# A fused decoder layer: ternary weights quantised ahead of the read gate, beta's shift as one matmul, relu and means on ScalarE, new orders

### What is the reference?

```python
def _L0_attn_ref(x, Wr, Wf, Wc, Wo, ln_scale):
    r, f, c = silu(x @ Wr), sigmoid(x @ Wf), silu(x @ Wc)
    h = scan of h[t] = f[t] * h[t-1] + (1 - f[t]) * c[t] over the sequence
    return r * rmsnorm(h, ln_scale) @ Wo

def _L0_xattn_ref(input1, input2, theta_w, ...):      # 256 rows, 512 columns
    theta_x, phi_x, g_x = theta_w @ input2, phi_w @ input1, g_w @ input1     # 128 x 512 each, plus biases
    t_x = softmax(theta_x.T @ phi_x) applied to g_x
    h = relu(normalised over (l, t) of t_x * ln_gamma + ln_beta)
    return out_w @ h + out_b + input2

def _L0_ffn_ref(x, weight, bias, ln_gamma, ln_beta):
    xn = layernorm(x, ln_gamma, ln_beta)
    w_q = clip(round(weight / (mean(abs(weight)) + 1e-5)), -1, 1)
    return xn @ w_q.T + bias

x = x + _L0_attn_ref(_layernorm(x), ...)      # x: 16 x 256 x 512, f32
x = x + _L0_xattn_ref(_layernorm(x), ctx, ...)
x = x + _L0_ffn_ref(x, ...)
```

### What does the change do?

- The mean of the absolute feed weights and the thresholds are computed between the gates instead of in the mix, and is_below and ternary move up with them: into the scan and the mix of the second batch element.
- Beta's shift: VectorE sums the quantised weights times beta over the four tiles (beta_rows, 4 passes of 128x512), and one f32 matmul with the averaging matrix adds the partitions. The 8 matmuls and the high and low parts of beta go.
- relu and the four means of the last norm (z_mean) go from VectorE to ScalarE.
- The step that adds epsilon to the variance goes for the first two norms; three constant columns in the statistics record stand for it.
- The dummies become 13 at the start and four small groups behind the arrival of the rows and their statistics (3, 3, 2, 3).
- The orders of all lists change; the forget gate of the second element comes ahead of its candidate, w_low(C, 1) ahead of stat(1, 0), and mix, theta, scores and feed are reordered.

```diff
-WARM, WARM_MORE = 24, 4
+WARM, WARM_FIRST_ROWS, WARM_ROWS, WARM_STATS, WARM_SPREAD = 13, 3, 3, 2, 3
...
+            def eps_records(b):
+                pool.memset(B[b].raw[:, :, 6:8], 0.0).then_inc(eps_done, 1)
+                pool.memset(B[b].raw[:, :, 8:9], D * EPS).then_inc(eps_done, 1)
...
-                pool.wait_ge(done[0].ve, s + 1)
-                pool.tensor_tensor(B[0].rstd[:, s:s + 1], B[0].ve[:, s:s + 1], minus_half[:, 0:1], ALU.pow).then_inc(done[0].rstd, 1)
+                pool.wait_ge(done[0].mv, s + 1)
+                pool.tensor_tensor(B[0].rstd[:, s:s + 1], B[0].mv[:, s, 1:2], minus_half[:, 0:1], ALU.pow).then_inc(done[0].rstd, 1)
...
-            def beta_rows(k):
-
-                pool.wait_ge(cols_here, 16)
-                pool.wait_ge(const_done, 5)
-                pool.tensor_scalar(beta_w[:, k * P:(k + 1) * P], avg[:, :], beta_c[:, k:k + 1], float(P), ALU.mult, ALU.mult)\
-                    .then_inc(beta_done, 1)
-
-            def beta_low():
-                pool.wait_ge(beta_hi_done, 1)
-                pool.tensor_tensor(beta_lo, beta_w[:, :], f32(beta_hi), ALU.subtract).then_inc(beta_done, 1)
-
...
+            def relu(b):
+                act.wait_ge(done[b].t_aff, 2)
+                act.activation(B[b].gt[:, :], B[b].gt[:, :], ACT.Relu).then_inc(done[b].relu, 1)
+            def z_mean(b, s):
+
+                act.wait_ge(done[b].res, ST + s + 1)
+                act.activation(B[b].mv[:, s, 0:1], B[b].z_sum[:, s:s + 1], ACT.Copy, scale=-1.0 / D).then_inc(done[b].mv, 1)
...
-            def warm_up(count, rows):
-
-                if rows:
-                    pe.wait_ge(done[0].ve, rows)
+            def warm_up(count):
                 for _ in range(count):
                     pe.matmul(theta_bank(1)[:, 0:P], avg[:, :], avg[:, :], start=True, stop=True)
+
+            def warm_rows(s, count):
+
+                pe.wait_ge(x_here[0][s], 16)
+                warm_up(count)
+
+            def warm_stats(count):
+
+                pe.wait_ge(done[0].raw, ST)
+                warm_up(count)
+
+            def warm_spread(count):
+
+                pe.wait_ge(done[0].mv, ST)
+                warm_up(count)
 
...
+                if (b, e) == (1, 2):
+                    pe.wait_ge(thr_done, 2)
...
             def mean_abs():
 
                 pe.wait_ge(abs_done, 1)
-                pe.wait_ge(done[1].r, 2)
+                pe.wait_ge(done[1].tanh_f, PAIRS)
...
                 pe.wait_ge(done[0].t_aff, 1)
-                pe.wait_ge(beta_done, KT + 1)
-                for k in range(KT):
-                    pe.wait_ge(q_done, k + 1)
-                    cut = slice(k * P, (k + 1) * P)
-                    pe.matmul(bias_sums[:, :], beta_hi[:, cut], wq[:, k, :], start=(k == 0), stop=False)
-                    mm = pe.matmul(bias_sums[:, :], beta_lo[:, cut], wq[:, k, :], start=False, stop=(k == KT - 1))
-                mm.then_inc(bias_mm, 1)
-
-
-            warm_up(WARM, 0)
-            warm_up(WARM_MORE, ST)
+                pe.wait_ge(beta_done, KT)
+                pe.matmul(bias_sums[:, :], avg[:, :], beta_w[:, :], start=True, stop=True).then_inc(bias_mm, 1)
+
+
+            warm_up(WARM)
+            warm_rows(0, WARM_FIRST_ROWS)
...
-            candidate(1, 0)
             forget_gate(1, 0)
             forget_gate(1, 1)
-            candidate(1, 1)
             forget_gate(1, 2)
             forget_gate(1, 3)
+            candidate(1, 0)
+            candidate(1, 1)
+            r_gate(0, 0)
+            r_gate(0, 1)
             candidate(1, 2)
             candidate(1, 3)
-            r_gate(0, 0)
-            r_gate(0, 1)
+            mean_abs()
             r_gate(0, 2)
             r_gate(0, 3)
             r_gate(1, 0)
+            theta(0)
             r_gate(1, 1)
             r_gate(1, 2)
+            sum_squares(0)
+            mix_upper(0, 0)
+            mix_lower(0, 0)
             r_gate(1, 3)
-            sum_squares(0)
-            theta(0)
             mix_upper(0, 1)
-            mix_upper(0, 0)
-            mean_abs()
-            mix_lower(0, 0)
             mix_lower(0, 1)
+            theta(1)
...
             beta_product()
             feed_upper(0, 0)
             attn_out(1, 0)
+            turn_z(0, 1)
             attn_out(1, 1)
-            turn_z(0, 1)
+            feed_upper(0, 1)
+            turn_z(1, 0)
             feed_lower(0, 0)
-            turn_z(1, 0)
-            feed_upper(0, 1)
+            feed_lower(0, 1)
             feed_upper(1, 0)
-            feed_lower(0, 1)
             turn_z(1, 1)
             feed_lower(1, 0)
             feed_upper(1, 1)
...
+                if ln == LN1:
+                    dve.wait_ge(eps_done, 2 * b + 2)
...
-            def var_eps(b, ln):
-                if ln == LN3:
-
-                    dve.wait_ge(done[b].sq, 2 + ST)
-                    dve.tensor_scalar(B[b].ve, B[b].z_sq, (1.0 + EPS) / D, EPS * EPS, ALU.mult, ALU.add)\
-                       .then_inc(done[b].ve, 1)
-                else:
-                    dve.wait_ge(done[b].mv, ln * ST + ST)
-                    dve.tensor_scalar(B[b].ve, B[b].mv[:, :, 1], EPS, None, ALU.add).then_inc(done[b].ve, 1)
-
-            def var_eps_first(s):
-                dve.wait_ge(done[0].mv, s + 1)
-                dve.tensor_scalar(B[0].ve[:, s:s + 1], B[0].mv[:, s, 1:2], EPS, None, ALU.add).then_inc(done[0].ve, 1)
...
+            def beta_rows(k):
+
+                dve.wait_ge(q_done, k + 1)
+                if k == 0:
+                    dve.wait_ge(done[0].low, 2)
+                    dve.tensor_scalar(beta_w[:, :], f32(wq[:, k, :]), beta_c[:, k:k + 1], None, ALU.mult).then_inc(beta_done, 1)
+                else:
+                    dve.wait_ge(beta_done, k)
+                    dve.scalar_tensor_tensor(out=beta_w[:, :], in0=f32(wq[:, k, :]), scalar=beta_c[:, k:k + 1],
+                                             in1=beta_w[:, :], op0=ALU.mult, op1=ALU.add).then_inc(beta_done, 1)
+
             def bias_sum():
+
                 dve.wait_ge(bias_mm, 1)
                 dve.wait_ge(lt_here, 16)
-                dve.tensor_tensor(bias, bias_sums[:, :], bias, ALU.add).then_inc(bias_done, 1)
+                dve.scalar_tensor_tensor(out=bias, in0=bias_sums[:, :], scalar=float(P), in1=bias, op0=ALU.mult, op1=ALU.add)\
+                   .then_inc(bias_done, 1)
...
             w_low(C, 0)
+            w_low(C, 1)
             stat(1, 0, LN1)
-            w_low(C, 1)
+            stat(1, 1, LN1)
             mean_var(1, 0, LN1)
-            stat(1, 1, LN1)
             mean_var(1, 1, LN1)
-            var_eps(1, LN1)
+            forget_pairs(0)
             norm(1, 0, LN1)
-            forget_pairs(0)
...
+            threshold()
...
+            ternary(0)
...
             t_norm(0)
-            relu(0)
             t_stats(1)
             residual_2(0, 0)
             t_square(1)
-            z_mean(0, 0)
             t_shift(1)
             norm(0, 0, LN3)
             t_var(1)
             t_gamma(1)
+            t_norm(1)
             residual_2(0, 1)
-            t_norm(1)
-            z_mean(0, 1)
-            relu(1)
             bias_sum()
             norm(0, 1, LN3)
+            residual_2(1, 0)
+            var_eps(0)
             z_low(0, 0)
-            residual_2(1, 0)
-            var_eps(0, LN3)
-            z_mean(1, 0)
             norm(1, 0, LN3)
+            residual_2(1, 1)
             z_low(0, 1)
-            residual_2(1, 1)
-            z_mean(1, 1)
             z_low(1, 0)
+            var_eps(1)
             norm(1, 1, LN3)
-            var_eps(1, LN3)
             residual_3(0, 0)
+            z_low(1, 1)
             residual_3(0, 1)
-            z_low(1, 1)
             residual_3(1, 0)
             residual_3(1, 1)
```

More of the change, by code:

```diff
@@ L116, in batch @@
             hi, lo = w_hi[SPENT[b]], w_lo[SPENT[b]]
-            small = own("small", [P, 59])
+            small = own("small", [P, 65])
             at = [0]
@@ L129, in batch @@
                 gx=own("gx", [P, KT, L]), gt=own("gt", [P, D]), fz=xn, fin=wide(r),
-                raw=cut(6 * ST).rearrange("p (s n) -> p s n", s=ST), mv=cut(2 * ST).rearrange("p (s n) -> p s n", s=ST),
+                raw=cut(9 * ST).rearrange("p (s n) -> p s n", s=ST), mv=cut(2 * ST).rearrange("p (s n) -> p s n", s=ST),
                 ve=cut(ST), rstd=cut(ST), m_ve=cut(ST), m_rstd=cut(ST), nmax=cut(KT), rsum=cut(KT), rinv=cut(KT),
@@ L142, in build @@
         raw_q = raw_b
-        below_w, beta_w = B[1].gt, B[0].gt
-        beta_hi, beta_lo = w_hi[SPENT[1]][:, 3, :], w_lo[SPENT[1]][:, 3, :]
+        below_w, beta_w = B[1].gt, B[0].plain
         bank = lambda b, n: B[b].banks[n]
@@ L170, in build @@
         bias_sums = turned_z(0, 1)
-        quant_sum = mixed(1, 1)[:, 0:1]
+        quant_sum = bank(1, 3)[:, 0:1]
         x_here = [[sem(f"x_here_{b}_{s}") for s in range(ST)] for b in range(BATCHES)]
@@ L181, in build @@
         const_done = sem("const_done")
```

(226 more changed lines are left out.)

13 lines of the change are left out of this document (2 added, 11 removed).

### Where does the old version spend its time?

One profiled execution on the slowest core, in us unless ns is written; L12 is line 12 of the kernel. 1 busy time (PEld: TensorE's weight loads), 2 busy tenths in 40 slices (PEclk: granted clock), 3 DMA queues, 4 the chain that ended last, 5 costly groups with the idle time before them and its releaser, 6 DMA issues.

```text
span 108.1 us, 1859 instructions; the slowest of 8 cores (106.2 to 108.1 us)
## 1 busy us (share of the span) xinstructions
PE 100.5 (93%) x618; PEld 84.6 (78%) x618; DVE 81.8 (76%) x230; ACT 53.5 (50%) x97; POOL 58.0 (54%) x66
## 2 busy tenths in 40 slices
PE   2998999899999999999999999999999989999950
PEld 2997899789999999998788768868847527858730
DVE  0035795965998899998999897979776479999850
ACT  5002666829077916937560006899988300727200
POOL 4022000039969999998775988991640202088700
PEclk9999999999999999999999999999999999999999
DMA  2979999989998700000000000000000000000273
GB/s 50 83 92 240 313 265 335 275 214 318 293 211 308 285 36 0 6 0 0 0 3 3 0 9 0 0 0 0 0 0 0 6 0 0 0 0 0 109 182 97
DMA packets 3465, 10.08 MB, mean 93 GB/s; under 512 B 512, under 2 KB 512, under 8 KB 3200
## 3 DMA queue, kind: packets, MB, share of 16 engines
q1 hardware_dynamic: 3456, 9.97, 34.3%
HBM read 8.92 MB, written 1.05 MB: 92 GB/s over the span
## 4 chain that ended last, share of the span: by engine, by line
PE 72%; DMA 10%; DVE 7%; SPq 6%; issue 1%; POOL 1%
DMA x<-x_dram 10%; PE tree L803 7%; SPq L206 6%; PE bank L665 5%; PE bank L661 5%; PE bank L663 5%; PE bank L729 4%; PE bank L721 4%; PE bank L723 3%; PE tree L765 3%; PE tree L754 3%; PE bank L794 3%; PE tree L844 2%; PE bank L844 2%; PE tree L665 2%; PE tree L661 2%
## 5 line engine op out<-in xcount | busy, mean ns | idle before, releaser
L975 DVE BATCH_NORM_STATS2 small<-x 128x6 f32<-128x512 f32 x8 | 5.5, 686 | 8.6 <-DMA x<-x_dram 8.5
L278 POOL TENSOR_TENSOR small<-small,minus_half 128x2 f32<-128x2 f32 x5 | 4.3, 865 | 13.9 <-DVE small L989 12.9
L635 PE MATMUL tree<-avg 128*128 128x128 f32 x56 | 8.7, 327 | 2.5 <-POOL centre L268 2.0
L635 PEld LDWEIGHTS tree<-avg 128*128 128x128 f32 x56 | 8.3, 239 | 2.7 <-POOL centre L268 2.0
L665 PE MATMUL bank<-x_lo,wr_hi 128*128 128x256 f32 x32 | 9.1, 283 | 0.0
L661 PE MATMUL bank<-x_hi,wr_hi 128*128 128x256 f32 x32 | 9.0, 282 | 0.0
L663 PE MATMUL bank<-x_hi,wr_lo 128*128 128x256 f32 x32 | 9.0, 280 | 0.0
L354 POOL TENSOR_SCALAR gt<-raw_b,thr 128x512 f32<-128x512 f32 x4 | 6.4, 1606 | 3.2 <-DVE wq L1028 3.2
L803 PE MATMUL tree<-pt,gx 128*128 128x512 f32 x16 | 7.5, 602 | 0.0
L315 POOL TENSOR_TENSOR small<-small,minus_half 128x1 f32<-128x1 f32 x2 | 1.1, 564 | 10.9 <-DVE small L1209 10.9
L347 POOL TENSOR_TENSOR r<-x,lt 128x512 f32<-128x512 f32 x4 | 5.5, 1380 | 2.7 <-DVE lt L1034 2.7
(11 more groups left out here) (210 smaller groups left out, 348.9 us busy)
## 6 DMA issues: line engine op xcount, KB each, us to landing
x<-x_dram SPq DMA_DIRECT2D x4, 256.0 KB, 9.0
raw_a<-wf_dram SPq DMA_DIRECT2D x4, 256.0 KB, 9.8
raw_b<-wc_dram SPq DMA_DIRECT2D x2, 512.0 KB, 10.7
prob<-wr_dram SPq DMA_DIRECT2D x2, 512.0 KB, 11.0
ctx<-ctx_dram SPq DMA_DIRECT2D x2, 512.0 KB, 15.5
raw_a<-wo_dram SPq DMA_DIRECT2D x2, 512.0 KB, 13.4
raw_b<-wq_dram SPq DMA_DIRECT2D x1, 1024.0 KB, 16.3
lt<-lt_dram SPq DMA_DIRECT2D x1, 1024.0 KB, 18.4
```

Source lines behind the costliest of these rows:

```text
L635: pe.matmul(theta_bank(1)[:, 0:P], avg[:, :], avg[:, :], start=True, stop=True)
L975: dve.bn_stats(B[b].raw[:, s, :], B[b].x[:, s, :]).then_inc(done[b].raw, 1)
```

### How long did it take before?

| | before |
|---|---|
| time, median of 3 runs | 109.52 us (109.3 to 110.01) |
| the profiled execution | 109.94 us, span of its slowest core 108.1 us |
| PE busy | 100.5 us (93%), 618 matmuls |
| DVE busy | 81.8 us (76%), 230 instructions |
| ACT busy | 53.5 us (50%) |
| POOL busy | 58.0 us (54%) |
| chain that ended last, by engine | PE 72%, DMA 10%, DVE 7%, SPq 6% |

### What was predicted before the run?

The prediction took TensorE to bound the kernel almost everywhere, with VectorE close behind at the end. Its sum was 109.5 - 0.65 - 0.45 + 0.1 = 108.5, less about 0.3, so 108.2 us, between 107.1 and 109.3.

### Faster or slower?

Run time went up by 4.4%.

The changed kernel takes 114.51 us (median of 6 runs, 113.96 to 115.74), the kernel before 109.42 us (109.16 to 110.59): ratio 1.044, 95% interval 1.0405 to 1.0479. Timed again on another chip the ratio was 1.046 (1.037 to 1.056). On some chips the cores of one half often ran at a lower clock, so the times of the experiments are those of the undisturbed runs, beside undisturbed runs of the kernel before on the same chip.

A forecast was written before the change was run, and what follows sets the result against it.

The forecast's parts named there:

- just arrive in time: Second scan: three early ternary steps of about 0.75 us and GpSimd's comparisons finish soon enough for theta(1) and mix(1).
- 0.1 us allowed for a miss: Second scan: time added to the forecast in case the early quantising steps come late for theta(1) and mix(1).
- The reason given for the count: Second batch element: theta(1) and mix(1) were said to come later too, leaving time for the early quantising steps.
- The way named for the other side: Second scan starved by early quantising: TensorE stands 2 to 3 us before mix(1), about 110.3 us; slower by over 1%: 0.08.
- Early gain, 0.45 us: At 20.45 us: TensorE's idle 0.45 us for wc_lo, delayed by stat(1, 0), goes with the new order.
- The tail's gain, 0.65 us: Feed stage at the end: less TensorE work, limited by VectorE, and a better order after it save 0.65 us.
- The saving from the one beta matmul: Tail, TensorE: 8 beta matmuls of 0.23 us give way to one f32 matmul of 0.43 us, 1.4 us less.
- VectorE bounds the feed stage: Tail: norm(0, 1) waits behind residual_2 and bias_sum, steps near 0.74 us; turn_z(1, 0) starts at about 97.0, before 97.39.
- Another 0.3 us from the other reorderings: Remaining TensorE waits: the other changes of order save about 0.3 us more, from 108.5 to 108.2 us.

### Why was the prediction wrong?

Forecast was 108.2 us, between 107.1 and 109.3. Measured were 114.5 us, and 109.4 us before.

**The main cause.** Two of the four steps that finish the quantised weights on VectorE (ternary), put into the second scan and right behind it, ran against GpSimd. ternary(1) began just behind GpSimd's 2.39 us subtraction ctx_low(1) and took 2.93 us instead of 0.75. ternary(2) began just behind an add of sum_tiles(1) and took 1.76. Everything of the second element stands behind them: on seven of eight cores TensorE waited 1.7 us ahead of theta(1) and 0.6 us in mix_upper(1, 0), and the stretch from the first mix to the values of attention went from 16.45 to 19.11 us. With ternary(1) alone moved eight VectorE instructions later, the same instructions and the same amount of work, it took 0.74 us, the stretch 16.26 us on seven of eight cores, and the kernel 1.022 to 1.023 of the time before instead of 1.044 to 1.046 (three runs on two chips, no interval). That is about half of the loss.

**The step that failed** is the count that the early steps "just arrive in time" for theta(1) and mix(1), made with 0.75 us for each ternary and with 0.1 us allowed for a miss; the miss was 2.66 us. The price of 0.75 us was read where no wide GpSimd instruction ran beside the step. The traces show two kinds of VectorE steps. Those of the scan read one operand from PSUM and kept their time while GpSimd was busy: four of 252 to 256 columns took 0.42 to 0.43 us each beside a GpSimd add of 1.31 us (core 6). The two ternary steps read both tensors from SBUF, began behind a GpSimd instruction and ended 0.54 to 0.55 us behind its end. With ternary(2) moved to another place beside the same GpSimd add it took 1.43 us, again 0.55 us behind the add's end. The Trainium skill, "SBUF — State Buffer", section "Who interferes with whom", says that a VectorE instruction with two SBUF inputs contends with a GpSimd instruction that reads SBUF, and calls the port pair behind it "an exclusive lock". This case's trace agrees for wide instructions, with the 2.93 and 1.76 us above; with GpSimd idle the same step took 0.74 us. It does not show it for a narrow one: with ternary(1) moved, ternary(2) began 0.07 us behind a GpSimd instruction on only two columns that lasted 0.72 us, and took 0.75 us. The kernel before had the sign as well: the norms of the second element ahead of attention, each reading and writing one tensor in SBUF, took 2.11 us together beside two GpSimd instructions of 1.27 and 1.29 us, where those of the first element took 1.00. Core 5 of the kernel before:

```profile
60.41 1.00 DVE L1008 TENSOR_SCALAR xn<-x,small 128x512 f32<-128x512 f32 x2
...
67.31 2.11 DVE L1008 TENSOR_SCALAR xn<-x,small 128x512 f32<-128x512 f32 x2
```

```profile
66.42 1.27 POOL L342 TENSOR_TENSOR ctx<-ctx,x 128x512 f32<-128x512 f32 x1
67.84 1.29 POOL L306 TENSOR_TENSOR wr_lo<-plain,wr_hi 128x512 fp32r<-128x512 f32 x1
```

The reason given for the count was wrong by half as well: theta(1) does not come later. The new order has it ahead of mix(1) and no longer behind it; with ternary(1) clear of GpSimd TensorE began it 7.1 us behind the first mix, against 11.9 us in the kernel before, which had 1.44 us of gate work more ahead of the first mix. Only mix(1) came later. Alone this cost nothing, as TensorE did not wait at theta(1) once ternary(1) was clear, but it left less time for a late scan.

**The way named for the other side was the right one**, early quantising that starves the second scan, but slower by over 1% was given a chance of only 0.08, and it was priced at 110.3 us, as a delay of 2 to 3 us alone. The size of the delay, given without a sum, came out, as the middle lost 2.66 us; its cause, a step held up by GpSimd, was not in it, and more came with it.

**Early gain, 0.45 us: wrong.** It was to come from TensorE's wait for the low part of the candidate weights (wc_lo), which the new order was to remove. That wait stood on the slowest core of the profile; of the eight cores only two had it. The first stretch became 1.04 us longer in the mean, 0.14 us of it the early mean, which was in the second stretch before. sum_squares(0) now stands ahead of a gate block of 1.44 us that used to cover it, and waits for a product that hangs on ScalarE's and GpSimd's lists: forget products behind the first comparison of the feed weights, that behind the thresholds, those behind weights that land at different times on different cores. It waited 0.6 us on core 1 and 1.9 us on core 6. On core 6 the granted clock, full until that wait, stood at 0.50 in the 6 us behind it, which is 1.2 of 2.4 GHz, and the mix matmuls came 0.43 us apart instead of 0.23:

```profile
48.00:52.00 4.00, 2.12 (x17) 1.91 (x15) 3.77 (x22) 0.59 (x2) 3.65 (x6) 0.94 0.00 0
52.00:58.00 6.00, 6.00 (x17) 4.84 (x17) 5.55 (x16) 0.64 (x2) 5.20 (x4) 0.50 0.00 0
```

On that core TensorE did not wait at theta(1): the slowed mix filled the time, and the second stretch took 18.96 us, as long as on the others. With ternary(1) moved, the core whose clock fell took 17.79 us for it where the others took 16.26. Only the slowest core counts, so such a core costs more than its share in the mean.

**The tail's gain, 0.65 us: right on TensorE, but hardly any of it reached the end.** From attend(0) to the last matmul 25.29 us were measured against 25.88, 0.59 us less, on all cores within 0.1 us. The saving from the one beta matmul was put too high, at 1.4 us: it was priced like one of the two TensorE instructions of 0.43 us that make up an f32 matmul of the attention's output, so it takes 0.86 us and not 0.43, and saves 1.0 us. Core 1 of the changed kernel:

```profile
L876 PE MATMUL tree<-plain,avg x2: 592/594/595, 94.6 to 95.0; 128*128 128x512 f32 x2
```

The 0.65 us did not hang on it, as VectorE bounds the feed stage, as said: turn_z(1, 0) came 0.5 us sooner, and TensorE still waited 0.22 us at turn_z(0, 1) for its norm. Behind the last matmul most or all of the gain was lost: that piece grew from 3.85 to 4.76 us in the mean, and was 4.21 us in another execution. The last store was issued 0.1 us later after the last matmul and took 2.6 to 4.6 us to land, 2.4 to 3.5 us before; why it landed later no run shows.

**Another 0.3 us from the other reorderings: wrong.** The scores lost 0.82 us. TensorE waited 0.6 us for the last norm, which took 1.5 us instead of 0.55 behind a GpSimd sum of 1.26 us; with that norm moved up, the wait went and only 0.07 us came back.

**What stays open.** With ternary(1) moved, the kernel is still 2% slower than before. The traces put it in the first stretch (late landing), in the scores and behind the last matmul, but no run gave it back in time: with the gate block again ahead of sum_squares(0) the kernel took 112.2 us, and with the norm moved too 111.6 us, one run each, against 109.5 us. Nor is taking the early quantising out the answer: with all its parts late the kernel took 1.022 of the time before, since then the scores hold ternary and beta steps together and take 14.48 us instead of 12.61.

### What carries over to other kernels?

When work moves to another place on VectorE, price it there: look which wide GpSimd instruction will run beside it, and whether the step's operands lie all in SBUF. A list with TensorE at 100% has no slack shown in its waits, so an order that puts a dependent step ahead of its cover needs the arrival of the slowest core, not of the one in the profile. And compare stretches between the same matmuls on all cores: in the changed kernel the three behind the first mix agreed within 0.2 us, where the spans of the cores differed by up to 5 us.

### What did the runs show that was not expected?

- A VectorE step's place against GpSimd was worth 2.2 us for a step of 0.75 us (ternary(1)), and moving it put the next one clear as well (1.76 to 0.75 us).
- The landing of the same weights differs by microseconds between cores of one run: in the changed kernel ScalarE began on the second half of Wo's weights at 28.7 us on core 3 and at 33.6 us on core 6, on both after standing for them.
- One wait of 1.9 us at TensorE was followed by the granted clock of 0.50 on that core, while waits of 0.6 and 1.7 us on core 1 left it at 1.00. The length of the wait alone does not decide: with ternary(1) moved, a wait of 1.55 us at sum_squares(0) was followed by 0.66.
